# A quantised feed-forward kernel: x0 loaded in column halves, one weight tile ahead, and the last pair's low half in two pieces

## The diff under test

The transfers at the start are reordered: one weight tile goes first, then x0 as two halves of 512 columns over all 128 partitions (before: two halves of 64 rows), then the other weights in loads of 1, 2, 2 and 2 tiles, with the load of x1 between them and on the sync queue. The turning and splitting of x0 goes by pieces of 2, 2 and 4 tiles in place of 4 and 4, in other PSUM banks, and the front's products of pairs 0 and 1 are interleaved differently. Four products on zeros follow the scale's in place of two, and the one behind the turning is gone. ScalarE's high part of pair 3 is taken before the copies of pair 0's output to low. At the end, the second half of the last pair is split into two pieces of 256 columns: both high products run first, then each low piece as it is ready.

```diff
--- before.py
+++ after.py
...
     WARM = 4
-    WARM_SCALED = 2
-    WARM_TURNED = 1
+    WARM_SCALED = 4
     FRONT = 2
-    SECOND_TURN = 1
-    SECOND_SPLIT = 3
...
     out_pairs = out.rearrange("(n b) d o -> n (b d) o", b=BP)
-    WQ_STEP = 2
+    WQ_LOADS = [(0, 1), (1, 2), (2, 4), (4, 6), (6, 8)]
+    WQ_LOAD_OF = [n for n, (a, b) in enumerate(WQ_LOADS) for _ in range(a, b)]
+    TURNS = [[(0, 2), (2, 4), (4, 8)], [(0, 4), (4, 8)]]
...
     def rows(b):
...
         s_bias = sem("bias_loaded")
...
         s_x0 = sem("first_pair_x_loaded")
...
+        last_pieces = [(slice(NH, NH + NE), slice(0, NE)), (slice(NH + NE, O), slice(NE, NH))]
+        turned_ps = [[o_ps[0][:, 0:NE], end_ps[0][:, 0:NE], o_ps[0][:, cols(1)]],
+                     [o_ps[1][:, cols(0)], o_ps[1][:, cols(1)]]]
         def w_pieces(k):
...
             def load_x(pair, s):
...
-            def load_wq(k):
-                ks = slice(k, k + WQ_STEP)
-                sp.dma_start(wq_words[:, ks, :], wq_rows[:, ks, :]).then_inc(s_wq[k // WQ_STEP], DMA)
-            sp.dma_start(res[0][rows(0), :], x_pairs[0, rows(0), :]).then_inc(s_x0, DMA)
-            for k in range(0, KT, WQ_STEP):
-                load_wq(k)
+            def load_wq(n):
+                ks = slice(*WQ_LOADS[n])
+                sp.dma_start(wq_words[:, ks, :], wq_rows[:, ks, :]).then_inc(s_wq[n], DMA)
+            load_wq(0)
+            sp.dma_start(res[0][:, cols(0)], x_pairs[0, :, cols(0)]).then_inc(s_x0, DMA)
+            load_wq(1)
+            load_wq(2)
+            load_x(1, 1)
+            load_wq(3)
+            load_wq(4)
...
             def add_bias(pair, s, r):
...
                     pool.wait_ge(s_bias, DMA)
-                    pool.wait_ge(s_turned, TWO * (pair + 1))
+                    pool.wait_ge(s_turned[pair], len(TURNS[pair]))
...
-            def front_high(pair, h):
-                act.wait_ge(s_turned, TWO * pair + h + 1)
-                nc.scalar.activation(front_hi[pair][:, h * KH:(h + 1) * KH, :].rearrange("p j c -> p (j c)"),
-                                     o_ps[pair][:, cols(h)], ACT.Copy).then_inc(s_front_hi, 1)
+            def front_high(pair, n):
+                first, end = TURNS[pair][n]
+                act.wait_ge(s_turned[pair], n + 1)
+                nc.scalar.activation(front_hi[pair][:, first:end, :].rearrange("p j c -> p (j c)"),
+                                     turned_ps[pair][n], ACT.Copy).then_inc(s_front_hi[pair], 1)
+            def widen(k):
+                for n, c in enumerate(w_pieces(k)):
+                    act.wait_ge(s_w16, w_ready(k, n))
+                    nc.scalar.activation(w[:, k, c], w16[:, k, c], ACT.Copy).then_inc(s_w, 1)
+                    if k == 0:
+                        front_high(0, n)
...
             act.dma_start(scale_sb[:, :], scale.rearrange("(a o) -> a o", a=1)).then_inc(s_scale, DMA)
-            act.dma_start(res[0][rows(1), :], x_pairs[0, rows(1), :]).then_inc(s_x0, DMA)
-            act.dma_start(res[1][:, :], x_pairs[1, :, :]).then_inc(s_x[1], DMA)
+            act.dma_start(res[0][:, cols(1)], x_pairs[0, :, cols(1)]).then_inc(s_x0, DMA)
...
                 nc.scalar.activation(scale_bc[:, cols(h)], o_ps[1][:, cols(h)], ACT.Copy).then_inc(s_scale_bc, 1)
-            front_high(0, 0)
             for k in range(KT):
-                for n, c in enumerate(w_pieces(k)):
-                    act.wait_ge(s_w16, w_ready(k, n))
-                    nc.scalar.activation(w[:, k, c], w16[:, k, c], ACT.Copy).then_inc(s_w, 1)
-                if k == 0:
-                    front_high(0, 1)
-                if k == SECOND_SPLIT - 1:
+                widen(k)
+                if k == 1:
                     front_high(1, 0)
-                if k == SECOND_SPLIT:
+                if k == 4:
+                    front_high(0, 2)
+                if k == 6:
...
             def period(pair, s, r):
...
                     pick(0, 0)
-                elif exists(pair + 1):
+                elif exists(pair + 1) and not (isinstance(pair, int) and pair == FRONT):
...
                         pick(pair, s % TWO)
+                if isinstance(pair, int) and pair == 1:
+                    act.wait_ge(s_g, HALVES * FRONT)
+                    take_high(FRONT + 1, 1)
...
             def g_low(pair, two, h):
...
                     dve.wait_ge(s_last_ghi, h + 1)
-                    nc.vector.tensor_tensor(gg[two][1][:, cols(h)], g_ps[h][:, :], gg[two][0][:, cols(h)].bitcast(fp32),
-                                            ALU.subtract).then_inc(s_last_glo, 1)
+                    for c, at in ([(cols(0), slice(0, NH))] if h == 0 else last_pieces):
+                        nc.vector.tensor_tensor(gg[two][1][:, c], g_ps[h][:, at], gg[two][0][:, c].bitcast(fp32),
+                                                ALU.subtract).then_inc(s_last_glo, 1)
...
-            def front_low(pair, h):
-                ks = slice(h * KH, (h + 1) * KH)
-                dve.wait_ge(s_front_hi, TWO * pair + h + 1)
-                nc.vector.tensor_tensor(front_lo[pair][:, ks, :].rearrange("p j c -> p (j c)"), o_ps[pair][:, cols(h)],
-                                        front_hi[pair][:, ks, :].bitcast(fp32).rearrange("p j c -> p (j c)"),
-                                        ALU.subtract).then_inc(s_front_lo, 1)
+            def front_low(pair, n):
+                first, end = TURNS[pair][n]
+                dve.wait_ge(s_front_hi[pair], n + 1)
+                nc.vector.tensor_tensor(front_lo[pair][:, first:end, :].rearrange("p j c -> p (j c)"),
+                                        turned_ps[pair][n],
+                                        front_hi[pair][:, first:end, :].bitcast(fp32).rearrange("p j c -> p (j c)"),
+                                        ALU.subtract).then_inc(s_front_lo[pair], 1)
...
             for k in range(KT):
-                dve.wait_ge(s_wq[k // WQ_STEP], DMA)
+                dve.wait_ge(s_wq[WQ_LOAD_OF[k]], DMA)
...
                                             ).then_inc(s_w16, 1)
-                if k < TWO:
-                    front_low(0, k)
-                if k in (SECOND_SPLIT, SECOND_SPLIT + 1):
-                    front_low(1, k - SECOND_SPLIT)
-            def add_last(n, c, h):
+                if k == 1:
+                    front_low(0, 0)
+                    front_low(0, 1)
+                if k == 3:
+                    front_low(1, 0)
+                if k == 5:
+                    front_low(0, 2)
+            front_low(1, 1)
+            def add_last(target, source, h):
                 dve.wait_ge(s_last_o, h + 1)
-                end = res[LAST % SLOTS]
-                nc.vector.tensor_tensor(end[:, c], end_ps[h][:, c.start - h * NH:c.stop - h * NH], end[:, c], ALU.add
+                nc.vector.tensor_tensor(res[LAST % SLOTS][:, target], source, res[LAST % SLOTS][:, target], ALU.add
...
             def period(pair, s, r):
...
                     dve.wait_ge(s_xb, PAIRS)
-                    add_last(0, cols(0), 0)
+                    add_last(cols(0), end_ps[0][:, :], 0)
...
                 if isinstance(pair, int) and pair - 1 == LAST:
-                    add_last(1, slice(NH, NH + NE), 1)
-                    add_last(2, slice(NH + NE, O), 1)
+                    for n, (c, _) in enumerate(last_pieces):
+                        add_last(c, end_ps[1 - n][:, 0:NE], n + 1)
...
-            def turn(pair):
+            def turn(pair, n):
                 x_rows = res[pair][:, :].rearrange("p (t j) -> p j t", j=KT)
-                for j in range(KT):
-                    turned = nc.tensor.transpose(o_ps[pair][:, j * P:(j + 1) * P], x_rows[:, j, :], unit[:, :])
-                    if j % KH == KH - 1:
-                        turned.then_inc(s_turned, 1)
+                first, end = TURNS[pair][n]
+                for j in range(first, end):
+                    turned = nc.tensor.transpose(turned_ps[pair][n][:, (j - first) * P:(j - first + 1) * P],
+                                                 x_rows[:, j, :], unit[:, :])
+                turned.then_inc(s_turned[pair], 1)
...
             def front_product(pair, k):
...
-            def front_products(pair, ks):
-                pe.wait_ge(s_front_hi, TWO * pair + ks[0] // KH + 1)
-                pe.wait_ge(s_front_lo, TWO * pair + ks[0] // KH + 1)
-                for k in ks:
-                    front_product(pair, k)
-                    if pair == 0 and k == SECOND_TURN:
-                        pe.wait_ge(s_x[1], DMA)
-                        pe.wait_ge(s_scale_bc, HALVES)
-                        turn(1)
+            def front_x(pair, n):
+                pe.wait_ge(s_front_hi[pair], n + 1)
+                pe.wait_ge(s_front_lo[pair], n + 1)
...
             def front():
...
                 pe.wait_ge(s_x0, TWO * DMA)
-                turn(0)
-                for _ in range(WARM_TURNED):
```

(63 more changed lines are left out.)

## The computation

```python
def cond(x, condition, weights):              # x (128, 64, 1024) f32
    W = weights[condition]                    # (128, 64, 64) f32
    return einsum('bct,bcd->bdt', x, W)

def ffn(x, w_q, scale, bias):                 # w_q (1024, 1024) int8, scale and bias f16
    w = w_q.astype(float16) * scale[None, :]
    return einsum('bsi,io->bso', x, w) + bias

return x + ffn(cond(x, itok_B_0_15, L0_cond_weights), L0_ffn_w_q, L0_ffn_scale, L0_ffn_bias)
```

## The kernel as it stood

| | |
|---|---|
| time, median of 3 | 561.16 us (560.5 to 562.28) |
| the profiled execution: its time, its span | 561.14 us, 558.8 us |
| PE busy | 549.7 us (98%) |
| DVE busy | 484.8 us (87%) |
| POOL busy | 435.4 us (78%) |
| ACT busy | 386.8 us (69%) |
| PE busy from 0 to 9.10 us | 1.83 + 2.01 + 2.38 us |
| PE busy from 28.30 to 39.40 us | 9.79 of 11.10 us |
| PE busy from 39.40 to 549.00 us | 509.51 of 509.60 us |
| granted TensorE clock | 1.00 in every stretch up to 549 us |

### One profiled run, no edit

One profiled execution on the slowest core, in us unless ns is written; L12 is line 12 of the kernel. 1 busy time (PEld: TensorE's weight loads), 2 busy tenths in 40 slices (PEclk: granted clock), 3 DMA queues, 4 the chain that ended last, 5 costly groups with the idle time before them and its releaser, 6 DMA issues.

```text
span 558.8 us, 9308 instructions
## 1 busy us (share of the span) xinstructions
PE 549.7 (98%) x2333; PEld 438.5 (78%) x2333; DVE 484.8 (87%) x461; ACT 386.8 (69%) x591; POOL 435.4 (78%) x197
## 2 busy tenths in 40 slices
PE   7999999999999999999999999999999999999996
PEld 4867888888888888888888888888888888888884
DVE  4899988988988988988988988988988988898964
ACT  4887677677677677677677677677677677676672
POOL 0268878778778778778778778778778778788774
PEclk9999999999999999999999999999999999999999
DMA  8635564665665564565565565565565566566422
GB/s 220 153 98 178 200 198 161 205 197 164 202 199 164 202 204 159 202 206 165 194 205 163 195 206 170 188 206 171 189 207 176 183 207 183 175 205 189 157 111 113
DMA packets 52460, 101.56 MB, mean 182 GB/s; under 512 B 3298, under 2 KB 35299, under 8 KB 52452
## 3 DMA queue, kind: packets, MB, share of 16 engines
q1 hardware_dynamic: 52082, 100.55, 55.9%
q10 hardware_dynamic: 370, 0.92, 0.5%
HBM read 67.90 MB, written 33.55 MB: 182 GB/s over the span
## 4 chain that ended last, share of the span: by engine, by line
PE 94%; DVE 3%; DMA 1%; issue 1%; ACT 0%; SPq 0%; DVEq 0%
PE g_ps L491 82%; PE o_ps L551 10%; PE g_ps L513 1%; DVE gg L427 1%; DMA wq_words<-in_L_ffn_w_q_dram 1%; DVE xt L415 1%; PE end_ps L513 1%; DVE w L442 0%; PE end_ps L569 0%; PE o_ps L504 0%; ACT w L365 0%; DVE both L482 0%; ACT gg L339 0%; ACT gg L343 0%; DVE x_lo L434 0%
## 5 line engine op out<-in xcount | busy, mean ns | idle before, releaser
L491 PE MATMUL g_ps<-w,xt_hi 128*128 128x512 f32 x992 | 392.0, 395 | 1.2 <-DVE gg L427 1.2
L491 PE MATMUL g_ps<-w,xt_lo 128*128 128x512 f32 x992 | 392.8, 396 | 0.0
L343 ACT ACTIVATE gg<-g_ps 64x512 fp32r<-64x512 f32 x248 | 147.5, 595 | 144.4 <-PE g_ps L491 140.8
L283 POOL TENSOR_TENSOR res<-res,both 128x1024 f32<-128x1024 f32 x63 | 152.4, 2418 | 91.8 <-DVE both L482 91.8
L491 PEld LDWEIGHTS g_ps<-w,xt_lo 128*128 128x128 f32 x992 | 186.8, 188 | 45.2
L491 PEld LDWEIGHTS g_ps<-w,xt_hi 128*128 128x128 f32 x992 | 186.0, 188 | 46.0 <-issue 1.6
L482 DVE TENSOR_TENSOR both<-o_ps,low 64x1024 f32<-64x1024 f32 x126 | 154.0, 1222 | 45.1 <-ACT low L401 43.0
L427 DVE TENSOR_TENSOR gg<-g_ps,gg 64x512 fp32r<-64x512 f32 x248 | 170.9, 689 | 11.3 <-ACT gg L343 2.9
L266 POOL TENSOR_TENSOR xt_lo<-xt,xt_hi 128x1024 fp32r<-128x1024 f32 x62 | 150.0, 2419 | 26.2 <-ACT xt_hi L317 26.2
L415 DVE STREAM_TRANSPOSE xt<-xq 128x1024 f32<-128x1024 f32 x62 | 141.2, 2277 | 1.9
L277 POOL TENSOR_TENSOR res<-res,bias_bc 128x1024 f32<-128x1024 f32 x64 | 138.0, 2157 | 0.0
(11 more groups left out here) (41 smaller groups left out, 51.6 us busy)
## 6 DMA issues: line engine op xcount, KB each, us to landing
out_dram<-res SPq DMA_DIRECT2D x63, 512.0 KB, 7.6
xq<-in_x_dram SPq DMA_DIRECT2D x248, 128.0 KB
res<-in_x_dram SPq DMA_DIRECT2D x62, 512.0 KB, 6.9
wq_words<-in_L_ffn_w_q_dram SPq DMA_DIRECT2D x4, 256.0 KB, 7.4
res<-in_x_dram ACTq DMA_DIRECT2D x1, 512.0 KB, 6.8
table<-in_L_cond_weights_dram SPq DMA_DIRECT2D x2, 256.0 KB, 8.7
res<-in_x_dram SPq DMA_DIRECT2D x1, 256.0 KB, 3.8
res<-in_x_dram ACTq DMA_DIRECT2D x1, 256.0 KB, 4.2
```

The costliest lines, as they stand in the source:

```text
L283: nc.gpsimd.tensor_tensor(res[t][:, :], res[t][:, :], both[two][:, :], ALU.add).then_inc(s_res, 1)
L343: nc.scalar.activation(gg[two][b][rows(b), cols(h)], source[h][rows(b), :], ACT.Copy).then_inc(s_ghi, 1)
L491: last = nc.tensor.matmul(g_ps[h][:, :], part[two][:, k, :], w[:, k, cols(h)], start=(k == 0 and part is xt_hi), stop=(k == KT - 1 and par ...
```

## Timing with the edit

The kernel needs nearly the same time, 0.34% less.

The changed kernel takes 559.10 us (median of 9, 558.16 to 559.97) against 561.28 us for the kernel before (9 runs): ratio 0.9966, 95% interval 0.9955 to 0.9977, so 2.2 us or 0.34% faster. The profiled execution took 559.1 us with a span of 557.1 us (before: 561.14 and 558.8).

What follows compares the result with a forecast made beforehand. TensorE was taken to bound the kernel from about 39 us, after a DMA, VectorE and ScalarE chain and before a short serial tail; -1.0 - 0.9 + 0.5 - 0.6 = -2.0 gave 559.1 us, range 557.7 to 560.9.

Steps and rivals of the forecast that it cites:

- The earlier first product: Front: with one weight tile loaded ahead of x0, the first product moves from 9.07 to near 8.1 us, 1.0 us gained.
- shorter products: Front: more warming products and no idle wait end the early long spacing sooner; up to 1.9 us, half counted, 0.9 us.
- The moved copy: Before the steady state: the 1.06 us copy to xt_hi moves ahead of copies VectorE needs; half charged, 0.5 us lost.
- The end in two pieces: End: the serial low half (0.69 us) and adds (0.76 us) overlap with the products in two pieces, 0.6 us gained.
- The sum: Whole kernel: the front's two gains, the copy's charge and the end's gain total -2.0 us, giving 559.1 us.
- The way to no gain: Front: early spacing stays, VectorE's four more small operations take back the earlier start; 561.0 us; chance of same time 0.36.

## Afterwards

### Why the prediction was right, and where some of its terms were not

The forecast of 559.1 us was met (559.10 measured, 2.2 us faster). The main cause is the order of the loads: with one weight tile loaded ahead of x0, VectorE starts on the weights at 4.85 us in place of 7.07 and TensorE's first product runs at 7.91 in place of 9.07. The new loads alone, in the otherwise old kernel, gave 558.85 us, so all the rest of the change together added nothing to them; the changed kernel with the old loads took 562.25 us, and with only the weights put behind x0 again 561.09 us. In that last kernel x0 came late as well (turned at 7.29 us in place of 5.94), so it shows what the order is worth and not the tile alone. Column or row halves for x0 made 0.2 us (559.10 and 559.33), which the intervals don't resolve.

- **The earlier first product was put at 1.0 us.** The profile shows 1.16 us. The loads alone are worth 2.3 us, though: an earlier first product also brings the short products earlier (in that kernel at about 12 us, not 15.68), and this term and the next cannot be counted apart.
- **Half of 1.9 us was counted for shorter products, by two more products on zeros and no idle TensorE before the front.** In size this held. With two warming products taken away again the changed kernel took 560.06 us, 1.0 us more; filling the idle stretches of the kernel before with products on zeros, and nothing else, gave 559.96 us, 1.2 us less. Filling them beside the new loads in the old front gained nothing, though (558.96 against 558.85 us). The early spacing of 0.42 to 0.43 us is 512 columns at the lower of TensorE's two levels, 1.2 GHz. The granted-clock column reads 1.00 there; it reads 0.50 at the same spacing from 11 to 14 us in the changed kernel with the old loads. The Trainium skill, TensorE: Matmul & The Clock Gate, "Part 1: The HAM clock gate (the "warmup" mystery)", gives 426.7 ns for it and says that activity releases the higher level; the trace agrees on both (with the idle stretches filled the products are short from 9.45 us on, without from 15.68). Its 215.7 ns for the higher level is less than the 0.233 us seen here.
- **The moved copy was charged 0.5 us.** ScalarE's copy to xt_hi for pair 3 now runs ahead of its copies of pair 0's output to low. VectorE's wait for low was 0.73 us, and the copy put back in its old place gave 558.16 us, 0.9 us less than the changed kernel (559.10) and 0.7 less than it took with the old end put back (558.84). The direction was right, the size too small.
- **The end in two pieces was credited 0.6 us, for the last low half and adds overlapping with the products; it gave nothing.** This is the step that failed, and the reason was named in the forecast only as something that "may hide some". With the old end put back the kernel took 558.84 us. In the kernel before, the changed kernel and the one with the old end the span ends 4.7 us after the issue of the store of pair 62 (554.12 to 558.8, 552.39 to 557.1, 551.81 to 556.5). That 512 KB store stands in front of the last pair's 512 KB; they leave at about 360 GB/s (1.05 MB in about 2.9 us), and the last pair's pieces are all issued before that stretch is over. So the half microsecond that the pieces saved was spent waiting behind that store. The Trainium skill, DMA: Bandwidth & Descriptors, "Anatomy of one DMA — SWDGE (gpsimd) path", fits a transfer by 2.0 us plus its bytes at 436 GB/s; worked out from that page, 1.05 MB as one transfer would take an estimated 4.4 us, near the 4.7 measured here on another kind of queue, where the rate was the lower 360 GB/s.
- **The sum.** Forecast -2.0, measured -2.2: the missing 0.6 us at the end and the 0.2 to 0.4 us too little for the copy were made good by the front, which was worth more than the 1.9 us counted for its two terms: VectorE's low halves of pair 0 began 2.72 us earlier (24.95 before, 22.23 after). So the total is better than its terms, and that it came out to 0.2 us is luck.
- **The way to no gain.** The forecast feared four more small operations in VectorE's chain. VectorE has one more at the start (five low pieces of x0 and x1 in place of four), and what its chain lost was the wait for low alone.

Where the rest of the front's gain went: the front ended 3.29 us earlier in the profile, pair 3 began 1.99 us earlier, the last g was copied 1.72 us earlier and the span was 1.7 us shorter. VectorE's chain from pair 0's low halves to pair 3 (transposes, subtractions and adds, 15.10 us, before 14.37) holds TensorE there. Of its length 0.73 us is the wait for low, and without it the chain is as long as before. When the transpose of pair 3 was moved ahead of that chain, the condition table's low half given to GpSimd and the copy put back, the chain fell to 12.59 us and the kernel took 556.74 us, 4.2 us below the kernel before: from pair 0's low halves on, that chain sets the start of the steady state. Where the chain itself starts still hangs on the front in the changed kernel: VectorE waits 0.50 us there for ScalarE's copies of pair 0's g.

Three points stay open. Which part of the new loads brings the gain (the tile ahead of x0, the smaller first loads, x1 moved to the sync queue), and what the smaller pieces of x0 and the new order of products do, was not tried by itself. Which of its edits made the version with the early transpose (556.74) faster than the copy put back alone (558.16) was not tried apart. And why x0's arrival depends so much on what is queued around it (7.29 us as column halves ahead of 256 KB weight loads, 6.17 as row halves there; 5.94 or earlier as column halves behind one tile, 6.48 as row halves) was not tried either; with the same loads it was 5.78 in the kernel before and 6.17 in the changed one, so 0.4 us of it is not due to the loads.

### What to carry to other kernels

Load first what the longest chain of small operations needs, even in a small piece, and check that it doesn't hold up the other input: the new order, with 128 KB of weights ahead of x0, was worth the whole change. Where the steady state begins behind another engine's chain, take work out of that chain (a transpose of 2.2 us moved ahead of it was part of the best version) before shortening the work of the engine that waits. At the end, look at when the last large store is issued and whether the transfers run without a gap from there; if they do, shortening the arithmetic behind that store gains little; here it gained nothing.

### What the runs showed that was not expected

- In the changed kernel with the old loads TensorE's products were short (0.47 us) at 10.04 us, right after an idle stretch of 2.15 us, and long again (0.78 at 11.84, granted clock 0.50) from about 11 to 14 us although TensorE was busy by then: the lower level came about 1 us after TensorE had work again.
- VectorE's add of 128x512 f32 with all operands in SBUF took 1.34 us beside a GpSimd add of the same shape and ended 0.54 us after it (551.54 and 551.00). The last pair's add of that shape with one operand in PSUM takes 0.69 us, also beside a GpSimd add (549.88 in the changed kernel). The cause was not tried.
- The two gains of the loads and of the filled idle stretches, 2.3 and 1.2 us alone, gave 558.96 us together, no more than the loads alone.
